# A unit of attention inputs loaded in the stage before it: single buffers make room in a four-stage kernel

## The chip, the cores and the metric

The kernel runs on one core of one Trainium2 chip. The metric is the device time in microseconds (us) of one execution, taken as the median of several runs. Engines are named as in the profile: PE is TensorE, DVE is VectorE, ACT is ScalarE, POOL is GpSimd, and SP is SyncE, which here issues all DMAs.

## The reference

Two layers over x of shape 4 x 2048 x 256, each with an attention part and a second part that both read the layer norm of x and are both added to x:

```python
xn = _layernorm(x)
x = x + recurrence(xn) + routed_attention(xn)          # 4 of 16 heads of width 64, chosen per sequence
xn = _layernorm(x)
x = x + causal_attention(xn) + channel_mix(xn)
# causal_attention: 16 heads of width 16
Q, K, V = xn @ W_q + b_q, xn @ W_k + b_k, xn @ W_v + b_v
attn = softmax(mask(Q K^T / 4));  out = (attn V) @ W_o + b_o
# channel_mix
xr = mu_r * xn + (1 - mu_r) * xn_prev;  xk = mu_k * xn + (1 - mu_k) * xn_prev
out = sigmoid(xr W_r^T) * (relu(xk W_k^T)^2 W_v^T)
```

## The kernel before, in words

The program is a row of stages, each an own block of engine programs with a barrier behind it: `recurrence`, `route`, `project0`, `attend0` (first attention), `between` (the middle stage), `attend1` (second attention), `close`. Buffers on chip belong to a stage and are freed at its end.

`between` goes over 16 blocks of 512 tokens (`NBLK` = 16, four blocks to a sequence, `QB` = 4). For each it sums x, the first attention's output projection and the recurrence; takes the layer norm; and forms Q, K, V and the channel mix. The products for Q, K and V are made from a high and a low part of both factors. Q and K leave as a high part (`hi`, written by ACT, L1196) and a low part (`lo`, written by DVE in `split`, L1267), V leaves through `vs` (DVE, L1295), the residual through `total` (DVE, L1320). `hi`, `lo`, `vs` and the mixed inputs `mix` have two buffers each, used in turn (`s.slot`). PE makes, for each block, Q (into `even_ps`), K (into `odd_ps`), the mix's key product (L1105, into `even_ps`, after DVE has read Q there), V, the gate product and the mix's value product (both L1113). The layer norm of the next block runs in between.

SP's program in `between` holds, per block t: the three loads of block t+2; the stores of `hi` (2 DMAs) and `lo` (2) to the DRAM tensor `parts1`; four stores of `vs` to `v1`; one store of `total` to `base`. All wait on the engine's semaphore first, in this order. ACT waits ahead of `hi` of block t, and DVE ahead of `lo`, until the stores of block t-2 have landed (`parts_out`, L1189, L1273). `pipelined` (L70 ff.) unrolls the loop: the first and last blocks are straight-line code, the rest a loop of four.

`attend1` goes over 16 units of (sequence, group of four heads); a unit reads only its own sequence. A unit's inputs are `qs`, `ks` (each from six DMAs of 256 KB to 16 partitions: the parts high, low, high and high, high, low) and `v` (one DMA of 1 MB). They have two buffers. SP's `load` (L1449) issues the 13 DMAs of unit t+1 at the start of its pass over unit t. PE's `pair` (L1498) makes the scores from which DVE takes the row maxima (`part`, L1626), 44 pairs ahead of the scores that ACT exponentiates (L1526, L1575); a row of maxima goes into `qs` by four small DMAs (L1470). Rows 32 to 63 and 96 to 127 of `ks` must hold ones where no load writes, which DVE sets first:

```python
# SyncE and TensorE of attend1 wait for these three
for w in range(W):
    e.memset(ks[w * HALF + HALF // 2:(w + 1) * HALF].bitcast(F32), 1.0).then_inc(consts, 1)
e.memset(peak[:], 0.0).then_inc(consts, 1)
```

Of the kernel before, what the change touches and what calls it, by code (L numbers as in the profile page):

```python
# [15 lines left out]
P = 128  # L16
# [12 lines left out]
LOWEST = -3.0e38  # L29

# [929 lines left out]
def between(nc, x, o0, yT, W_o0, b_o0, Wq, Wk, Wv, bq, bk, bv, b_o1, W_r, W_k, W_v, mu_r, mu_k, ident, parts1, v1, base, passed):  # L960
# [10 lines left out]
    HV = 2 * DH1  # L971
    with ExitStack() as ctx:
# [3 lines left out]
        whole, w_hi, w_lo = sb("whole", [P, 3, C, D]), sb("w_hi", [P, 3, C, D], F32R), sb("w_lo", [P, 3, C, D], F32R)  # L976
        natural = sb("natural", [P, 3, C, D])
# [19 lines left out]
        vs = sb("vs", [P, 2, S, H1, HV])  # L997
# [14 lines left out]
        hi_ready, lo_ready = sem("hi_ready"), sem("lo_ready")  # L1012
        rectified, squared, squashed = sem("rectified"), sem("squared"), sem("squashed")
        vs_ready, gated, total_ready = sem("vs_ready"), sem("gated"), sem("total_ready")
        parts_out, vs_out, total_out = sem("parts_out", 2), sem("vs_out", 2), sem("total_out")
# [5 lines left out]
        def _(e):  # L1021
            for w, v in ((wo, W_o0), (whole[:, 0], Wq), (whole[:, 1], Wk), (whole[:, 2], Wv)):
                e.dma_start(w[:] if w is wo else w, v.rearrange("(c p) h -> p c h", p=P)).then_inc(weights_in, 16)
# [10 lines left out]
            def body(at):  # L1034
# [9 lines left out]
                if cur is not None:  # L1044
                    s = cur
                    for a, (ready, tile) in enumerate(((hi_ready, hi), (lo_ready, lo))):
                        e.wait_ge(ready, (s.t + 1) * 4)
                        for r in range(2):
                            e.dma_start(at_step(parts_v, s.b)[s.q, a, r], tile[:, s.slot, 2 * r:2 * r + 2].bitcast(F32))\
                                .then_inc(parts_out[s.slot], 16)  # L1050
                    e.wait_ge(vs_ready, s.t + 1)
                    for g in range(H1 // G1):
                        e.dma_start(at_step(v1_v, s.b)[s.q, g],
                                    vs[:, s.slot, :, g * G1:(g + 1) * G1].rearrange("p s h e -> p s (h e)")).then_inc(vs_out[s.slot], 16)
# [4 lines left out]
            for slot in range(2):  # L1059
                e.wait_ge(parts_out[slot], 16 * STORES * NBLK // 2)  # L1060
                e.wait_ge(vs_out[slot], 16 * (H1 // G1) * NBLK // 2)
# [3 lines left out]
        def _(e):  # L1065
# [50 lines left out]
            def body(at):  # L1116
# [29 lines left out]
                if cur is not None:  # L1146
# [5 lines left out]
                    columns(even_ps, turned_w[:, 1], mix[:, s.slot, 1], kf_ready)  # L1152
# [3 lines left out]
                    tokens(even_ps, mix[:, s.slot, 0], turned_w[:, 0], r_ready)  # L1156
# [15 lines left out]
        def _(e):  # L1172
# [7 lines left out]
            def body(at):  # L1180
# [6 lines left out]
                if cur is not None:  # L1187
                    s, t = cur, cur.t
                    wait(e, parts_out[s.slot], s.turn * 16 * STORES)  # L1189
                    for o in range(4):  # L1190
# [5 lines left out]
                        e.activation(hi[:, s.slot, o], src, ACT.Identity, bias=bias[:, o:o + 1]).then_inc(hi_ready, 1)  # L1196
# [57 lines left out]
        def _(e):  # L1254
# [7 lines left out]
            def split(s, o):  # L1262
# [4 lines left out]
                e.scalar_tensor_tensor(out=lo[:, s.slot, o], in0=src, scalar=bias[:, o:o + 1], in1=hi[:, s.slot, o].bitcast(F32),  # L1267
                                       op0=ALU.add, op1=ALU.subtract).then_inc(lo_ready, 1)

            def body(at):  # L1270
                nxt, cur = at(1), at(0)
                if cur is not None:
                    wait(e, parts_out[cur.slot], cur.turn * 16 * STORES)  # L1273
                    split(cur, 0)
                    split(cur, 1)
# [14 lines left out]
                if cur is not None:  # L1290
# [3 lines left out]
                    wait(e, vs_out[cur.slot], cur.turn * 16 * (H1 // G1))  # L1294
                    e.tensor_tensor(vs[:, cur.slot, :, :, 0:DH1],  # L1295
# [26 lines left out]
                if nxt is not None:  # L1322
# [11 lines left out]
                    wait(e, r_ready, s.t - 1)  # L1334
                    wait(e, mixed, s.t * 2 * C)
                    for n in range(2):
                        if n > 0:
                            e.wait_ge(mixed, s.t * 2 * C + C)
                        for c in range(C):
                            e.tensor_scalar(share[:, n, c], xs[:, s.slot, c, 0:BLOCK], nu[:, n, c:c + 1], None, ALU.mult)\  # L1340
                                .then_inc(shared, 1)
                        for c in range(C):
                            e.wait_ge(shared, (s.t * 2 + n) * C + c + 1)
                            e.scalar_tensor_tensor(out=mix[:, s.slot, n, c], in0=xs[:, s.slot, c, 1:],
                                                   scalar=mu[:, n, c:c + 1], in1=share[:, n, c],
# [5 lines left out]
def attend1(nc, parts1, v1, o1, ident, pick, later, passed):  # L1351
# [11 lines left out]
    Q_PARTS, K_PARTS = (0, 1, 0), (0, 0, 1)  # L1363
# [60 lines left out]
    parts_v = parts1.rearrange("a r b (g u w d) n -> (b g) a r w d u n", g=H1 // G1, u=U, w=W)  # L1424
    o1_v = o1.rearrange("(b q s p) (g e) -> b g q p s e", b=B, p=P, s=S, g=H1 // G1)

    with ExitStack() as ctx:
        sb, pb, sem = names(nc, ctx, "attend1")
        qs, ks = sb("qs", [P, 2, U, T], F32R), sb("ks", [P, 2, U, T], F32R)
        v = sb("v", [P, 2, KT, G1 * HV])  # L1430
# [8 lines left out]
        consts, unit_in = sem("consts"), sem("unit_in", 2)  # L1439
# [8 lines left out]
        def _(e):  # L1448
            def load(s):  # L1449

                wait(e, pv_done, (s.t - 1) * NG)
                for r, (tile, order) in enumerate(((qs, Q_PARTS), (ks, K_PARTS))):
                    for n, a in enumerate(order):
                        for w in range(W):
                            first = w * HALF + n * DH1
                            e.dma_start(tile[first:first + DH1, s.slot].bitcast(F32), at_step(parts_v, s.t)[a, r, w])\
                                .then_inc(unit_in[s.slot], 16)
                e.dma_start(v[:, s.slot], at_step(v1, s.t)).then_inc(unit_in[s.slot], 16)

            def body(at):  # L1460
                if at(1) is not None:
                    load(at(1))
                for g in range(NG):
                    for _, t, n, rides in pairs_at(at, g):
                        for kind, q, s in rides:
                            e.wait_ge(item_read, number(t, n) + 1)
                            if kind == "peak":
                                for h in range(G1):
                                    m = h % W * HALF + R
                                    e.dma_start(qs[m:m + 1, s.slot, h // W, q * BLOCK:(q + 1) * BLOCK].bitcast(F32)  # L1470
# [7 lines left out]
            e.wait_ge(consts, 3)  # L1478
# [5 lines left out]
        def _(e):  # L1484
            def pair(s, t, n, rides):
# [4 lines left out]
                if s is not None:  # L1490
# [5 lines left out]
                    for w in (1, 0):  # L1496
                        rows = slice(w * HALF, w * HALF + R)
                        mm = e.matmul(bank[:, w, 0:width], qs[rows, s.slot, u_, tile:tile + P],  # L1498
                                      ks[rows, s.slot, u_, kc * BLOCK:kc * BLOCK + width], start=True, stop=(kc < q))
# [18 lines left out]
            def score(s, g, h):  # L1518
# [3 lines left out]
                if kt == 0 and h == 0:  # L1522
# [3 lines left out]
                e.matmul(score_ps[:, x % BANKS, off:], ks[rows, s.slot, h // W, kt * P:(kt + 1) * P],  # L1526
                         qs[rows, s.slot, h // W, q * BLOCK + off:(q + 1) * BLOCK], start=True, stop=True)\
                    .then_inc(scores_ready, 1)

            def pv(s, g):  # L1530
# [7 lines left out]
                for h in range(G1):  # L1538
                    mm = e.matmul(pv_ps[h * HV:(h + 1) * HV, off:], v[:, s.slot, kt, h * HV:(h + 1) * HV],  # L1539
# [20 lines left out]
            e.wait_ge(consts, 3)  # L1560
# [29 lines left out]
        def _(e):  # L1590
            def body(at):
# [20 lines left out]
        def _(e):  # L1612
            for w in range(W):
                e.memset(ks[w * HALF + HALF // 2:(w + 1) * HALF].bitcast(F32), 1.0).then_inc(consts, 1)
            e.memset(peak[:], 0.0).then_inc(consts, 1)
            e.wait_ge(consts, 3)
# [138 lines left out]
def program(nc, out, x, Wa, Wx, ba, bx, Lam, Wq0, bq0, Wk0, bk0, Wv0, bv0, Wr0, br0, Wo0, bo0,  # L1755
# [13 lines left out]
    with ExitStack() as ctx:  # L1769
# [6 lines left out]
        with nc.sbuf_tensor("program_xnT", [P, C, B * T], F32) as xnT:  # L1776
# [4 lines left out]
        between(nc, x, o0, yT, Wo0, bo0, Wq1, Wk1, Wv1, bq1, bk1, bv1, bo1, W_r, W_k, W_v, mu_r, mu_k,  # L1781
                ident[:], parts1, v1, base, passed)
        attend1(nc, parts1, v1, o1, ident[:], pick[:], later[:], passed)
# [16 lines left out]
```

## Time and profile before

| | us |
|---|---|
| median of 3 runs | 4147.28 |
| lowest and highest | 4140.88, 4157.58 |
| the profiled execution | 4155.63 |
| its span, first to last instruction | 4153.9 |
| PE busy | 3756.8 (90%) |
| DVE busy | 2937.8 (71%) |
| ACT busy | 2251.1 (54%) |
| `between`, first DMA issue to last | 1718.8 to 2185.2 |
| `attend1`, first instruction to PE's last | 2190.2 to 4058 |

The profile comes from one execution; the stages are told apart by the lines of the instructions. Where the text says "at 2185", it is microseconds from the start of the span.

### The profile page before, as it was taken

The numbers are of one execution on the slowest core, as the hardware profiler recorded it, in microseconds if no ns is written. First come the engines' busy times: TensorE is split into PE (matmuls) and PEld (weight loads), VectorE is DVE, ScalarE is ACT, GpSimd is POOL, SyncE is SP. The second block draws the span as 40 slices with busy tenths as digits, with TensorE's granted clock in tenths as the row PEclk, the third lists the DMA queues.
The fourth block names the chain that finished last, engine by engine and source line by source line (L and its number), as shares of the span: only waits on it lengthen the run. The fifth ranks groups of instructions, "written<-read, shape, count | busy, mean of one in ns | idle before, by whom it ended". The sixth has DMA issues, their size and how long they took to land. (4 is left out here: it accounts for less than half of the span.)

```text
span 4153.9 us, 78702 instructions
## 1 busy us (share of the span) xinstructions
PE 3756.8 (90%) x24496; PEld 2111.4 (51%) x24496; DVE 2937.8 (71%) x4030; ACT 2251.1 (54%) x4267; POOL 1437.3 (35%) x1842
## 2 busy tenths in 40 slices
PE   7666799999999999699993999999999999999998
PEld 3265355555555555488771444444444444444436
DVE  7744888878788886266665877777777777877731
ACT  6732345545455555334330766666666666766661
POOL 1100477777777777533320111111111111111110
PEclk9888799999999999799995999998899999989978
DMA  4358101101101100256554233333333333322207
GB/s 137 113 193 297 51 10 58 57 9 60 57 9 57 60 9 6 75 183 203 198 176 61 32 47 47 47 46 48 47 48 46 48 48 48 47 28 38 35 6 247
DMA packets 252831, 314.65 MB, mean 76 GB/s; under 512 B 65914, under 2 KB 193018, under 8 KB 240122
## 3 DMA queue, kind: packets, MB, share of 16 engines
q1 hardware_dynamic: 252410, 309.43, 28.9%
q8 instruction: 216, 3.54, 0.4%
q14 instruction: 205, 1.68, 0.2%
HBM read 166.11 MB, written 134.22 MB: 72 GB/s over the span
## 5 line engine op out<-in xcount | busy, mean ns | idle before, releaser
L1626 DVE TENSOR_REDUCE attend_part<-attend_item_ps 128x2 f32<-128x1024 f32 (+3 forms) x1280 | 1300.4, 1060 | 405.7 <-PE attend_item_ps L1498 270.7
L1575 ACT ACTIVATE attend_probs<-attend_score_ps 128x512 f32<-128x512 f32 (+3 forms) x2560 | 1179.2, 540 | 666.8 <-PE attend_score_ps L1526 663.9
L861 POOL TENSOR_TENSOR attend_sum_p<-attend_sum_p,attend_probs 128x512 f32<-128x512 f32 x640 | 886.3, 1412 | 231.8 <-ACT attend_probs L835 225.2
L835 ACT ACTIVATE attend_probs<-attend_score_ps,attend_scale_u 128x512 f32<-128x512 f32 x1024 | 625.1, 684 | 582.2 <-PE attend_score_ps L750 576.3
L1526 PE MATMUL attend_score_ps<-attend_qs,attend_ks 49*128 49x512 f32 (+3 forms) x2560 | 789.8, 469 | 68.8 <-DMA attend_qs<-attend_row 39.0
L1606 POOL TENSOR_SCALAR_AFFINE_SELECT attend_probs<-attend_probs 128x128 f32<-128x128 f32 x1024 | 290.5, 292 | 1591.4 <-ACT attend_probs L1575 1572.3
L884 DVE TENSOR_REDUCE attend_part<-attend_item_ps 128x1 f32<-128x512 f32 x1024 | 657.2, 685 | 122.7 <-PE attend_item_ps L760 117.8
L1498 PE MATMUL attend_item_ps<-attend_ks,attend_qs 48*128 48x512 f32 (+3 forms) x2560 | 621.3, 433 | 98.0 <-DMA attend_v<-v 54.6
L1526 PEld LDWEIGHTS attend_score_ps<-attend_qs,attend_ks 49*128 49x128 f32 x2560 | 346.9, 199 | 664.0 <-ACT attend_probs L1575 486.9
L1539 PE MATMUL attend_pv_ps<-attend_probs,attend_v 128*32 128x512 f32 (+3 forms) x5120 | 655.2, 586 | 3.2 <-ACT attend_probs L1575 2.3
L1498 PEld LDWEIGHTS attend_item_ps<-attend_ks,attend_qs 48*128 48x128 f32 x2560 | 371.2, 204 | 219.8 <-DVE attend_part L1626 122.6
L773 PE MATMUL attend_pv_ps<-attend_probs,attend_v 128*64 128x512 f32 x2048 | 468.2, 599 | 0.0
L760 PE MATMUL attend_item_ps<-attend_k_hi,attend_q_hi 64*128 64x512 f32 x1024 | 263.7, 480 | 55.9 <-DVE attend_part L884 28.7
L773 PEld LDWEIGHTS attend_pv_ps<-attend_probs,attend_v 128*64 128x64 f32 x2048 | 135.8, 137 | 252.4 <-issue 200.7
L750 PE MATMUL attend_score_ps<-attend_q_hi,attend_k_hi 64*128 64x512 f32 x1024 | 239.1, 445 | 6.7 <-issue 3.6
L750 PE MATMUL attend_score_ps<-attend_minus,attend_unit_row 64*128 64x512 f32 x1024 | 214.4, 401 | 0.0
L750 PE MATMUL attend_score_ps<-attend_q_hi,attend_k_lo 64*128 64x512 f32 x1024 | 213.5, 399 | 0.0
L750 PE MATMUL attend_score_ps<-attend_q_lo,attend_k_hi 64*128 64x512 f32 x1024 | 212.7, 398 | 0.0
L1504 PE MATMUL attend_item_ps<-program_later,program_pick 64*128 64x128 bf16 x2048 | 206.1, 233 | 0.0
L760 PEld LDWEIGHTS attend_item_ps<-attend_k_hi,attend_q_hi 64*128 64x128 f32 x1024 | 121.1, 195 | 165.4 <-DVE attend_part L884 125.6
L861 POOL TENSOR_TENSOR attend_sum_p<-attend_probs 128x512 f32<-128x512 f32 x64 | 80.8, 1284 | 324.7 <-ACT attend_probs L835 324.7
L1539 PEld LDWEIGHTS attend_pv_ps<-attend_probs,attend_v 128*32 128x32 f32 x5120 | 104.1, 111 | 156.1 <-ACT attend_probs L1575 88.2
(204 smaller groups left out, 4202.3 us busy)
## 6 DMA issues: line engine op xcount, KB each, us to landing
attend_v<-v SPq DMA_DIRECT2D x24, 1024.0 KB, 22.9
attend_qs<-parts SPq DMA_DIRECT2D x96, 256.0 KB, 8.9
attend_ks<-parts SPq DMA_DIRECT2D x96, 256.0 KB, 18.7
qk_hi<-project_hi SPq DMA_DIRECT2D x32, 512.0 KB, 4.2
qk_lo<-project_lo SPq DMA_DIRECT2D x32, 512.0 KB, 5.4
parts<-between_hi SPq DMA_DIRECT2D x32, 512.0 KB, 3.4
parts<-between_lo SPq DMA_DIRECT2D x32, 512.0 KB, 4.4
v<-between_vs SPq DMA_DIRECT2D x64, 256.0 KB, 3.0
```

The lines of the kernel that those rows point to most:

```text
L750: mm = e.matmul(score_ps[:, y % BANKS], lhs, rhs, start=(n == 0), stop=(n == 3))
L760: e.matmul(item_ps[:, slot], q_hi[rows, s.side, s.q * BLOCK + j * P:s.q * BLOCK + (j + 1) * P], k_hi[rows, s.side, kc * BLOCK:(kc + 1) * B ...
L773: mm = e.matmul(pv_ps[w * DH0:(w + 1) * DH0, :], v[:, s.side, x, w * DH0:(w + 1) * DH0], probs[:, x % RING, w], start=(x == 0), stop=(x == ...
L835: e.activation(probs[:, x % RING, w], score_ps[:, (x * W + w) % BANKS], ACT.Exp, scale=scale_u[:, s.side, w:w + 1]).then_inc(exp_done, 1)
L861: e.tensor_tensor(sum_p[:, s.slot, w], a, probs[:, x % RING, w], ALU.add).then_inc(added_p, 1)
L884: e.tensor_reduce(part[:, w, x // QB, x % QB:x % QB + 1], item_ps[:, slot], AX.X, ALU.max).then_inc(item_read, 1)
L1498: mm = e.matmul(bank[:, w, 0:width], qs[rows, s.slot, u_, tile:tile + P], ks[rows, s.slot, u_, kc * BLOCK:kc * BLOCK + width], start=True, ...
L1526: e.matmul(score_ps[:, x % BANKS, off:], ks[rows, s.slot, h // W, kt * P:(kt + 1) * P], qs[rows, s.slot, h // W, q * BLOCK + off:(q + 1) * ...
L1539: mm = e.matmul(pv_ps[h * HV:(h + 1) * HV, off:], v[:, s.slot, kt, h * HV:(h + 1) * HV], probs[:, (g * G1 + h) % RING, off:], start=(kt == ...
L1575: e.activation(probs[:, x % RING, off:], score_ps[:, x % BANKS, off:], ACT.Exp, scale=DH1 ** -0.5).then_inc(exp_done, 1)
L1606: e.affine_select(out=tile, in_=tile, compare_op=ALU.is_ge, fill=0.0, base=0, pattern=[[1, P]], channel_multiplier=-1).then_inc(masked, 1)
L1626: last = e.tensor_reduce(part[:, u_ * W:(u_ + 1) * W, j, kc], bank[:, :, 0:width], AX.X, ALU.max)
```

## The change

Buffers for one unit of the second attention (`qs`, `ks`, `v`: 40 KB on each partition) and its two load semaphores are created ahead of `between` and given to both stages. `attend1` uses them as its buffers for even units and makes only those for odd units itself.

To hold them, `between` gives up: the second buffer of `hi`, `lo`, `vs` and `mix`; half of `share`; and the own tiles of the weights `whole` and `natural`, which now lie in `lo` and `hi`. ACT, DVE wait ahead of `hi`, `lo` and `vs` of block t for the stores of block t-1 rather than t-2, and ahead of `mix` DVE waits for the gate product of the block before.

The load moves to a function `load_unit`. In `between`, SP issues unit 0's load (13 DMAs) after the store of `total` of block 13, the first block of the straight-line end. POOL sets the ones in the early `ks` at the start of `between`, once the weights are in, ahead of its own work. In `attend1`, POOL sets the ones of the second buffer, SP waits for them only ahead of unit 1's load, and PE and DVE wait only for `peak`.

```diff
-        whole, w_hi, w_lo = sb("whole", [P, 3, C, D]), sb("w_hi", [P, 3, C, D], F32R), sb("w_lo", [P, 3, C, D], F32R)
-        natural = sb("natural", [P, 3, C, D])
+        w_hi, w_lo = sb("w_hi", [P, 3, C, D], F32R), sb("w_lo", [P, 3, C, D], F32R)
...
-        share = sb("share", [P, 2, C, BLOCK])
-        mix = sb("mix", [P, 2, 2, C, BLOCK])
-        hi, lo = sb("hi", [P, 2, 4, BLOCK], F32R), sb("lo", [P, 2, 4, BLOCK], F32R)
+        share = sb("share", [P, C, BLOCK])
+        mix = sb("mix", [P, 2, C, BLOCK])
+        hi, lo = sb("hi", [P, 4, BLOCK]), sb("lo", [P, 4, BLOCK])
+
+        natural, whole = (tile[:, 0:3].rearrange("p n (c d) -> p n c d", c=C) for tile in (hi, lo))
...
-        vs = sb("vs", [P, 2, S, H1, HV])
+        vs = sb("vs", [P, S, H1, HV])
...
                     e.dma_start(at_step(base_v, s.t), total[:]).then_inc(total_out, 16)
+                    if isinstance(s.t, int) and s.t == NBLK - 3:
+
+                        e.wait_ge(parts_out, 16 * STORES * QB)
+                        e.wait_ge(vs_out, 16 * (H1 // G1) * QB)
+                        e.wait_ge(ones_ready, 2)
+                        load_unit(e, 0, first_qs, first_ks, first_v, parts1, v1, unit_in[0])
...
-                    wait(e, parts_out[s.slot], s.turn * 16 * STORES)
+                    wait(e, parts_out, t * 16 * STORES)
...
             e.memset(vs[:], 1.0).then_inc(prepared, 1)
+            e.wait_ge(prepared, 3)
+            for w in range(2):
+                rows = slice(w * P // 2 + P // 4, (w + 1) * P // 2)
+                e.memset(first_ks[rows].bitcast(F32), 1.0).then_inc(ones_ready, 1)
+            e.wait_ge(ones_ready, 2)
...
-                    wait(e, parts_out[cur.slot], cur.turn * 16 * STORES)
+                    wait(e, parts_out, cur.t * 16 * STORES)
...
-                    wait(e, vs_out[cur.slot], cur.turn * 16 * (H1 // G1))
+                    wait(e, vs_out, cur.t * 16 * (H1 // G1))
...
-                    wait(e, r_ready, s.t - 1)
+                    wait(e, r_ready, s.t)
...
+def load_unit(e, t, qs, ks, v, parts1, v1, arrived):
+
+
+    half = P // 2
+    parts_v = parts1.rearrange("a r b (g u w d) n -> (b g) a r w d u n", g=H1 // G1, u=G1 // 2, w=2)
+    for r, (tile, order) in enumerate(((qs, Q_PARTS), (ks, K_PARTS))):
+        for n, a in enumerate(order):
+            for w in range(2):
+                first = w * half + n * DH1
+                e.dma_start(tile[first:first + DH1].bitcast(F32), at_step(parts_v, t)[a, r, w]).then_inc(arrived, 16)
+    e.dma_start(v[:], at_step(v1, t)).then_inc(arrived, 16)
...
+                if isinstance(s.t, int) and s.t == 1:
+                    e.wait_ge(ones_ready, W)
+                load_unit(e, s.t, qs[s.slot], ks[s.slot], v[s.slot], parts1, v1, unit_in[s.slot])
...
-                if at(1) is not None:
+                if at(1) is not None and not (isinstance(at(1).t, int) and at(1).t == 0):
                     load(at(1))
...
-            e.wait_ge(consts, 3)
+            e.wait_ge(consts, 1)
...
         @block.gpsimd
         def _(e):
+            for w in range(W):
+                e.memset(ks[1][w * HALF + HALF // 2:(w + 1) * HALF].bitcast(F32), 1.0).then_inc(ones_ready, 1)
+            e.wait_ge(ones_ready, W)
+
...
-            for w in range(W):
-                e.memset(ks[w * HALF + HALF // 2:(w + 1) * HALF].bitcast(F32), 1.0).then_inc(consts, 1)
             e.memset(peak[:], 0.0).then_inc(consts, 1)
-            e.wait_ge(consts, 3)
+            e.wait_ge(consts, 1)
```

## Rows read from the trace of the kernel before

**Rows 1.** The page's head.
```profile
span 4153.9 us, 78702 instructions
```

**Rows 2.** The waits: engine, line, released by; total us, times, longest.
```profile
PE attend_item_ps L1498 <- DMA attend_v<-v: 54.6, 1, 54.6
```

**Rows 3.** Timeline, end of `between` to PE's first product of `attend1`: start, us, engine, instruction.
```profile
2185.21 0.37 SPq L1056 DMA_DIRECT2D base<-between_total  x1
2190.24 6.88 DVE L1614 MEMSET attend_ks<- 32x8192 f32 x1 [5.06 <-issue]
...
2205.86 0.17 DVE L1615 MEMSET attend_peak<- 128x128 f32 x1
2206.05 2.68 SPq L1456 DMA_DIRECT2D attend_qs<-parts  x6
...
2211.57 0.42 SPq L1458 DMA_DIRECT2D attend_v<-v  x1
...
2237.31 0.47 PE L1498 MATMUL attend_item_ps<-attend_ks,attend_qs 48*128 48x128 f32 x2 [54.65 <-DMA attend_v<-v]
```

**Rows 4.** Windows: stretch, length, busy of PE, PEld, DVE, ACT, POOL; clock, DMA share, GB/s.
```profile
2182.00:2183.00 1.00, 0.66 (x4) 0.23 (x2) 0.30 (x1) 0.00 (x0) 0.00 (x0) 1.00 0.00 0
...
2185.00:2186.00 1.00, 0.00 (x0) 0.00 (x0) 0.18 (x1) 0.00 (x0) 0.00 (x0) 0.50 0.00 0
...
2212.00:2220.00 8.00, 0.00 (x0) 0.00 (x0) 0.00 (x0) 0.00 (x0) 0.00 (x0) 0.50 1.06 120
```

**Rows 5.** Timeline of `between`, blocks 13 (base store), 14 (stores) and 15.
```profile
2138.12 0.37 SPq L1056 DMA_DIRECT2D base<-between_total  x1
2146.99 0.89 SPq L1049 DMA_DIRECT2D parts<-between_hi  x2
2148.41 1.49 SPq L1049 DMA_DIRECT2D parts<-between_lo  x2
...
2162.74 0.69 ACT L1196 ACTIVATE between_hi<-between_even_ps,between_bias 128x512 fp32r<-128x512 f32 x1 [3.34 <-PE between_even_ps L1082]
...
2166.45 0.40 PE L1082 MATMUL between_odd_ps<-between_xs_lo,between_w_hi 128*128 128x512 f32 x1
2167.74 1.41 DVE L1267 SCALAR_TENSOR_TENSOR between_lo<-between_even_ps,between_bias,between_hi 128x512 fp32r<-128x512 f32 x2
2169.20 3.70 PE L1105 MATMUL between_even_ps<-between_mix,between_turned_w 128*128 128x512 f32 x8 [2.36 <-DVE between_lo L1267]
```

**Rows 6.** Windows, the stretch in which block 14's parts leave.
```profile
2147.00:2154.00 7.00, 7.00 (x39) 5.38 (x38) 2.71 (x7) 3.89 (x4) 3.18 (x2) 1.00 0.78 301
```

**Rows 7.** Timeline of `attend1`: a load, the small DMAs behind it, and who waits.
```profile
2389.86 2.68 SPq L1456 DMA_DIRECT2D attend_qs<-parts  x6
...
2397.57 2.43 SPq L1470 DMA_DIRECT2D attend_qs<-attend_row  x4
...
2421.06 1.22 PE L1526 MATMUL attend_score_ps<-attend_qs,attend_ks 49*128 49x512 f32 x3 [3.50 <-DMA attend_qs<-attend_row]
```

**Rows 8.** DMA issues: count, KB each, median us to landing.
```profile
parts<-between_lo SPq DMA_DIRECT2D x32, 512.0 KB, 4.4
```

**Rows 9.** Timeline, start of `between`: POOL and DVE.
```profile
1718.86 3.51 POOL L1223 MEMSET between_vs<- 128x4096 f32 x1
...
1732.02 0.17 DVE L1256 TENSOR_SCALAR between_nu<-between_mu 128x4 f32<-128x4 f32 x1 [16.06 <-DMA between_bias_v<-in_L_attn_b_v]
...
1733.64 2.35 POOL L1232 TENSOR_TENSOR between_x_bias<-between_xin,between_bo 128x1024 f32<-128x1024 f32 x1 [11.27 <-DMA between_xin<-in_L_attn_x]
...
1751.12 1.22 DVE L1282 TENSOR_TENSOR between_x<-between_x_ps,between_x_bias 128x1024 f32<-128x1024 f32 x1 [11.28 <-issue]
```

**Rows 10.** Windows, stretches in which PE's clock comes back (columns as in rows 4).
```profile
1742.00:1746.00 4.00, 2.88 (x9) 2.51 (x10) 0.00 (x0) 2.35 (x3) 0.00 (x0) 0.50 0.41 131
1746.00:1750.00 4.00, 4.00 (x20) 3.47 (x19) 0.00 (x0) 0.00 (x0) 0.00 (x0) 0.74 0.00 0
...
2428.00:2440.00 12.00, 11.88 (x72) 5.40 (x69) 7.74 (x7) 7.32 (x15) 0.00 (x0) 0.74 0.00 0
```

More of the change, by code:

```diff
@@ L29 @@
 LOWEST = -3.0e38
+Q_PARTS, K_PARTS = (0, 1, 0), (0, 0, 1)
 class Step:
@@ L957, in _, with between @@
             pipelined(e, n_blocks, 2 * QB, body, ahead=2)
-def between(nc, x, o0, yT, W_o0, b_o0, Wq, Wk, Wv, bq, bk, bv, b_o1, W_r, W_k, W_v, mu_r, mu_k, ident, parts1, v1, base, passed):
+def between(nc, x, o0, yT, W_o0, b_o0, Wq, Wk, Wv, bq, bk, bv, b_o1, W_r, W_k, W_v, mu_r, mu_k, ident, parts1, v1, base, early, passed):
     x_v = x.rearrange("b (q s p) d -> (b q) p s d", p=P, s=S)
@@ L971, in between @@
     HV = 2 * DH1
+    first_qs, first_ks, first_v, unit_in = early
     with ExitStack() as ctx:
@@ L1021, in _ @@
         def _(e):
-            for w, v in ((wo, W_o0), (whole[:, 0], Wq), (whole[:, 1], Wk), (whole[:, 2], Wv)):
-                e.dma_start(w[:] if w is wo else w, v.rearrange("(c p) h -> p c h", p=P)).then_inc(weights_in, 16)
+            for w, v in ((wo[:], W_o0), (whole[:, 0], Wq), (whole[:, 1], Wk), (whole[:, 2], Wv)):
+                e.dma_start(w, v.rearrange("(c p) h -> p c h", p=P)).then_inc(weights_in, 16)
             for n, v in enumerate((W_r, W_k, W_v)):
@@ L1155, in body @@
                     e.wait_ge(rectified, t + 1)
-                    tokens(even_ps, mix[:, s.slot, 0], turned_w[:, 0], r_ready)
+                    tokens(even_ps, mix[:, 0], turned_w[:, 0], r_ready)
                 if nxt is not None:
@@ L1343, in body, with attend1 @@
                             e.wait_ge(shared, (s.t * 2 + n) * C + c + 1)
-                            e.scalar_tensor_tensor(out=mix[:, s.slot, n, c], in0=xs[:, s.slot, c, 1:],
-                                                   scalar=mu[:, n, c:c + 1], in1=share[:, n, c],
+                            e.scalar_tensor_tensor(out=mix[:, n, c], in0=xs[:, s.slot, c, 1:],
+                                                   scalar=mu[:, n, c:c + 1], in1=share[:, c],
                                                    op0=ALU.mult, op1=ALU.add).then_inc(mixed, 1)
             pipelined(e, NBLK, 4, body)
-def attend1(nc, parts1, v1, o1, ident, pick, later, passed):
+def load_unit(e, t, qs, ks, v, parts1, v1, arrived):
[7 more added lines that the diff above has]
+    e.dma_start(v[:], at_step(v1, t)).then_inc(arrived, 16)
+def attend1(nc, parts1, v1, o1, ident, pick, later, early, passed):
     units = B * H1 // G1
@@ L1780, in program @@
         attend0(nc, qk_hi, qk_lo, v0, gates, o0, ident[:], passed)
-        between(nc, x, o0, yT, Wo0, bo0, Wq1, Wk1, Wv1, bq1, bk1, bv1, bo1, W_r, W_k, W_v, mu_r, mu_k,
-                ident[:], parts1, v1, base, passed)
-        attend1(nc, parts1, v1, o1, ident[:], pick[:], later[:], passed)
+        with ExitStack() as inner:
+            sb, _, sem = names(nc, inner, "first")
+            early = (sb("qs", [P, G1 // 2, T], F32R), sb("ks", [P, G1 // 2, T], F32R), sb("v", [P, KT, G1 * 2 * DH1]),
+                     sem("unit_in", 2))
+            between(nc, x, o0, yT, Wo0, bo0, Wq1, Wk1, Wv1, bq1, bk1, bv1, bo1, W_r, W_k, W_v, mu_r, mu_k,
+                    ident[:], parts1, v1, base, early, passed)
+            attend1(nc, parts1, v1, o1, ident[:], pick[:], later[:], early, passed)
         close(nc, o1, base, Wo1, out, ident[:])
```

52 lines of the change are left out of this document (21 added, 31 removed).

## The prediction, made before the changed kernel was run

> **What bounds the kernel now.** I read the page's head first for the span [rows 1], then the list of waits. PE is busy 90% of the span, so I looked for the stretches in which it is not. Nearly all of its waits are shorter than 5 us; one stands out, 54.6 us ahead of the first product of the second attention, put down to the load of `v` [rows 2]. The timeline shows what fills it [rows 3]. The last store of the middle stage is issued at 2185.21. DVE starts its first instruction of the new stage at 2190.24 (landing of that store, barrier, start of the code). Two memsets of 6.88 us and one of 0.17 follow; only then, at 2206.05, does SP issue the first of 13 loads, and PE starts at 2237.31. So 47.1 us lie between DVE's first instruction and PE's first: 15.8 us of memsets, 31.3 us of load. The reader is to see that the two are in series and that nothing else runs (no engine busy, DMA share 1.06, 120 GB/s) [rows 4].
>
> **What is removed.** The early load and the ones leave this series. PE's first product then needs DVE's `peak` memset alone. DVE would reach it at 2190.24, as the first memset is reached now, and it is done 0.17 us later. PE's own code has so far had 50 us to arrive; DVE's first instruction shows what an engine pays without that, some 2 us at most, as its 5.06 us hold the landing and the barrier too [rows 3]. I take 1 us, bounds 0 and 2. PE starts at about 2191.4 rather than 2237.3: **45.9 us gained** (bounds 45 and 47), if the middle stage ends when it does now.
>
> **What the early load costs where it goes.** SP issues it behind block 13's `base` store, at 2138.5. The issue itself takes 5.9 us (2206.05 to 2211.99 in [rows 3]), so SP is free at 2144.4, before block 14's `hi` store, at 2146.99 [rows 5]. SP loses nothing. The waits ahead of the load are for four blocks' stores and for POOL's ones, all long done.
>
> The queue does lose. How long does the load hold it? From first issue to use it took 31.3 us with an idle chip [rows 3]. In the middle of `attend1`, issued at 2389.86, with the engines busy, small row DMAs put in the queue at 2397.57 are not usable until 2421.06, 31.2 us after the load's first issue [rows 7]. So two things: the load takes 31 us whatever runs beside it, and a DMA put behind it on SP's queue lands when the load has passed. A small one doesn't overtake.
>
> The Trainium skill ("SBUF — State Buffer", The DMA setup-cost knee) fits a DMA as 2 us plus its bytes over 436 GB/s; for this load's 4.2 MB that is an estimate of 11.6 us, it would be over by 2150, and the sum would stay at 45.9 us. The rows show 120 GB/s, and the same page's port table, with 104 GB/s for a destination of 16 partitions, is the part that agrees; by it the sum is the one worked out here.
>
> Now blocks 14 and 15. The load starts moving behind 0.5 MB of `base` (1.3 to 1.7 us, at the 386 GB/s that [rows 6] gives for its busy time or the 301 of the whole stretch) and ends at about 2138.5 + 31.3 + 0.5 to 1.5, so near 2170.5 for the data. Block 14's four stores of parts, 2.1 MB, are issued from 2146.99 and so lie behind it. Alone they keep the DMA engines busy for 0.78 x 7.00 = 5.5 us [rows 6]. They end near 2176, and with some 1 us to the semaphore near 2176.7.
>
> Before, ACT waited at `hi` of block 15 for block 13's stores. Now it waits for block 14's. It wrote the first `hi` at 2162.74 [rows 5]; it now can't before 2176.7, 14 us later. Part of this is slack: DVE took `lo` only at 2167.74, because it was mixing inputs, and PE stood idle for it until 2169.20 [rows 5]. In the new order: `hi` 0 at 2176.7 to 2177.4, then DVE's first two `lo`, 1.41 us, to 2178.8, then PE's L1105. PE is **9.6 us late** (2178.8 against 2169.2). The third and fourth `hi` and `lo` stay ahead of the V product. Queued behind ACT's wait are only the four `hi` and the relu, behind DVE's the `lo`; the mixing that stands ahead of it in DVE's order isn't held.
>
> The second price is the clock. PE ends K at 2166.85 and now waits about 12 us. In the rows, PE's last work ends within 2182 to 2183, at a clock of 1.00 (2.4 GHz), and over 2185 to 2186 the granted clock is 0.50 (1.2 GHz) [rows 4]. PE has 13.5 us of work left in block 15 (2169.2 to 2182.7). At half clock throughout that costs 13.5 us more. But the clock comes back on the way. In the first block PE is busy 2.9 of 4 us at 0.50, then 4 us solid at a mean of 0.74, so back near 1748, after about 5 us of work. In `attend1` PE resumes at 2421.06 after a wait and the mean is 0.74 over 2428 to 2440, so back near 2434, after 13 us [rows 10, 7]. Each us at half clock gives half of it away: 2.5 to 6.5 us. I take **4 us**, nearer the first, since its work is the same solid products.
>
> **What costs nothing, and its cover.** The other new waits of `between` repeat 14 times, so their slack matters. Block 14's last parts store is issued by 2149.9 and lands 4.4 us later, at 2154.3 [rows 5, 8]; block 15's first `hi` is at 2162.74 [rows 5]. Slack 8.4 us, and the blocks of the loop repeat the pattern. Beyond it each block would be late by the difference. `vs` has more, some 20 us. The `mix` wait is for a gate product that PE makes before the value product for which DVE has already waited: no time. At the start POOL now waits for `nu` at 1732.02, then sets ones: two memsets of 4096 elements per partition; `vs` took 3.51 us for that length [rows 9]. So 7.0 us, to 1739.1, and `x_bias` moves from 1733.64 to 1739.1, ending at 1741.5. DVE needs it at 1751.12 [rows 9]. Cover 9.6 us. In `attend1`, POOL's two memsets (7 us) precede masks that come 46 us later. Unit 1's load stays where it is relative to PE.
>
> **Sum.** -45.9 + 9.6 + 4.0 = **-32.3 us**. The profiled execution, 4155.6 us with a span of 4153.9, would be 4123.3. It is 8.4 us above the median of the runs; applied to the median, 4147.3 - 32.3 = **4115 us**, 0.8% less. The forecast's own range: gain 25 to 38 us (wait of ACT plus or minus 3, clock 2.5 to 6.5, PE's start 0 to 2), 4109 to 4122.
>
> **Rivals.**
> *No stall: all 45.9 us stay.* The stores would have to pass the load, or the load go faster among them. For it: stores read all 128 partitions while the load writes 16, so the limits differ. Against: small row DMAs did not pass [rows 7]. Time 4101. Chance 0.14. The skill's "DMA: Bandwidth & Descriptors" (Queues, rings and completion order) says descriptors of one queue are consumed in ring order on each DMA engine, which is against this rival; the trace agrees, by the 2421.06 row.
>
> *A longer stall: the gain falls under 20 us.* Instruction code of the straight-line end has to come over the same DMA engines that the load fills, the two last blocks both run late, or block 14 too finds a late store. From 13.6 us of loss now, it takes 11.6 more. For it: 31 us at a DMA share of 1.06 leave nothing spare [rows 4]. Against: in `attend1` the engines went on beside such a load. Time about 4132. Chance 0.20.
>
> *Slower: the single buffers cost each block.* The mechanism is ACT's wait at `hi` for the block before, in blocks 1 to 14. It decides when parts stores land 8.4 us later than now, and outweighs the gain at 45.9 / 14 = 3.3 us per block, so at a landing of 16.1 us (4.4 + 8.4 + 3.3) where the row says 4.4 [rows 8]. At 5 us per block: 4147 + 70 - 46 = 4171. Chance 0.04.
>
> The forecast keeps 0.62. The bound of 0.5% is 20.7 us, about what a measurement here can tell from no change (the three runs spread over 16.7). Faster: 0.62 + 0.14 = 0.76; same 0.20; slower 0.04. The range takes in the rival without stall (4101, less 4 for the runs' spread) and most of the longer stall: 4097 to 4134.
>
> **What would show it.** PE's wait ahead of L1498 gone or below 10 us, with loads issued right after block 13's `base` store. ACT's `hi` of block 15 released by a DMA of parts, 14 us late against its block; PE's L1105 of block 15 idle for about 12 us before; clock 0.50 in that stretch. `hi` of blocks 1 to 14 still released by PE. From `base` of block 15 to PE's first product of `attend1` about 6 us instead of 52. The prediction is wrong if block 15's `hi` waits for PE as now (then 4101), or if DMAs release `hi` in the earlier blocks (then up to slower).

## The result, and the profile after

| | before | after |
|---|---|---|
| median of 5 runs, us | 4147.28 (4138.28 to 4157.58) | 4108.98 (4105.42 to 4117.08) |
| ratio | | 0.9916, 95% interval 0.9897 to 0.9935 |
| profiled execution, us | 4155.63, span 4153.9 | 4107.82, span 4106.1 |

The change makes the kernel 38.3 us faster (27 to 43 by the interval); 32.3 were predicted. 4108.98 us lies inside the range and at the edge of the forecast's own one (4109 to 4122): its gain was to be 25 to 38 us. The profiled executions are 47.8 us apart, so the place where the time went has to be read at the boundary of the stages, and not from the spans.

The timeline of the kernel after, on SP, from block 13's `base` store to block 15's (start, us, engine, instruction), answers to [rows 5]:

```profile
2137.71 0.37 SPq L1059 DMA_DIRECT2D base<-between_total  x1
2138.20 3.01 SPq L1373 DMA_DIRECT2D first_qs<-parts  x6
2141.26 2.75 SPq L1373 DMA_DIRECT2D first_ks<-parts  x6
2144.05 0.42 SPq L1374 DMA_DIRECT2D first_v<-v  x1
2146.58 0.91 SPq L1053 DMA_DIRECT2D parts<-between_hi  x2
2148.28 4.61 SPq L1053 DMA_DIRECT2D parts<-between_lo  x2
2153.40 19.82 SPq L1056 DMA_DIRECT2D v<-between_vs  x4
2173.26 2.16 SPq L1059 DMA_DIRECT2D base<-between_total  x1
```

The load stands where it was expected, and the stores of block 14 behind it. The timeline of all engines a little later shows what that holds up:

```profile
2175.67 1.27 ACT L1204 ACTIVATE between_hi<-between_even_ps,between_bias 128x512 fp32r<-128x512 f32 x2 [16.70 <-DMA parts<-between_lo]
...
2176.46 1.41 DVE L1280 SCALAR_TENSOR_TENSOR between_lo<-between_even_ps,between_bias,between_hi 128x512 fp32r<-128x512 f32 x2 [9.06 <-ACT between_hi L1204]
...
2177.92 5.33 PE L1113 MATMUL between_even_ps<-between_mix,between_turned_w 128*128 128x512 f32 x8 [11.51 <-DVE between_lo L1280]
...
2195.52 0.37 SPq L1059 DMA_DIRECT2D base<-between_total  x1
...
2198.88 0.17 DVE L1637 MEMSET attend_peak<- 128x128 f32 x1 [3.39 <-PEq L974]
2199.09 0.47 PE L1518 MATMUL attend_item_ps<-first_ks,first_qs 48*128 48x128 f32 x2 [6.12 <-DVE attend_peak L1637]
```

Read it downwards. ACT's `hi` of block 15 now waits for a DMA, DVE's `lo` for ACT, PE for DVE. But PE's first product of the new stage starts 3.57 us after the last `base` store, where it took 52.1 us [rows 3]. The windows of the kernel after (length; busy of PE, PEld, DVE, ACT, POOL; clock, DMA share, GB/s) answer to [rows 4] and [rows 6]:

```profile
2148.00:2153.00 5.00, 5.00 (x32) 4.18 (x31) 1.10 (x2) 3.65 (x4) 2.60 (x2) 1.00 1.07 123
2168.00:2171.00 3.00, 0.00 (x0) 0.00 (x0) 0.00 (x0) 0.00 (x0) 0.00 (x0) 1.00 1.01 401
2171.00:2176.00 5.00, 0.00 (x0) 0.00 (x0) 0.00 (x0) 0.33 (x1) 0.00 (x0) 0.50 1.08 378
2178.00:2181.00 3.00, 3.00 (x4) 1.43 (x5) 1.19 (x2) 0.09 (x1) 0.00 (x0) 0.50 1.03 386
2181.00:2183.00 2.00, 2.00 (x6) 0.76 (x4) 0.00 (x0) 0.00 (x0) 0.00 (x0) 0.94 1.05 409
```

The first row is the load beside a working PE: 123 GB/s with the DMA engines counted as full, as on the idle chip. From 2168 the stores that were held move at about 400. Meanwhile, until ACT resumes at 2175.67, no compute engine has anything to do, and the clock falls to 0.50. It is back soon after 2181.

To compare kernels I use three lengths that don't depend on where a span began: from the issue of block 13's `base` store to that of block 15 (the end of `between`), from there to PE's first product of `attend1` (the handover), and from that product to the end of the span. The first two are the times printed in the timelines, subtracted.

| us | end of `between` | handover | sum | rest |
|---|---|---|---|---|
| before | 47.1 | 52.1 | 99.2 | 1916.6 |
| after | 57.8 | 3.6 | 61.4 | 1907.0 |

The sum falls by 37.8 us, and the medians by 38.3. That they agree so closely is partly luck, as the interval of the medians goes from 27 to 43. Block 13's store itself is issued at 2138.12 before and 2137.71 after, so the work ahead of it took the same time.

The rest is 9.6 us shorter. It isn't part of the gain as far as the medians can tell: here and in x1, x2 and x4 below, the medians fall by 38.3, 51.7, 42.2 and 40.2 us where the sums fall by 37.8, 48.5, 45.6 and 38.1. Nor is the start of `attend1` where the two kernels differ. Over the first 100 us from PE's first product the mean clock is 0.72 and 0.73, and PE gets through 568 and 572 products (before, then after):

```profile
2237.31:2337.31 100.00, 85.75 (x568) 40.88 (x568) 86.02 (x98) 37.48 (x82) 9.10 (x32) 0.72 0.32 46
```

```profile
2199.09:2299.09 100.00, 85.21 (x572) 40.85 (x573) 85.95 (x98) 37.44 (x82) 15.85 (x34) 0.73 0.32 46
```

They part later, where PE's waits for the small row DMAs change from one execution to the next: 39.0 us in sum before, 25.9 after, and 35.1 in x4, which is the changed kernel once more. I take the 9.6 us for the spread of one execution. One order is left unexplained: before, x3 and x7, in which PE stands idle longest ahead of `attend1`, have the longest rest of the nine kernels with the same `attend1`, with one profile each.

### The profile page after: what moved, and what is told of

Same layout as the page of the kernel before. It is cut to its first block and busy times, and to the rows that moved or that the text cites. A ratio compares the mean times of both kernels' runs of the same rounds, so it can differ in the third digit from the quotient of the medians.

```text
span 4106.1 us, 78708 instructions
## 1 busy us (share of the span) xinstructions
PE 3765.7 (92%) x24496; PEld 2117.9 (52%) x24496; DVE 2926.4 (71%) x4028; ACT 2251.5 (55%) x4267; POOL 1452.7 (35%) x1846
## 5 line engine op out<-in xcount | busy, mean ns | idle before, releaser
L1546 PE MATMUL attend_score_ps<-attend_qs,attend_ks 49*128 49x512 f32 (+3 forms) x1280 | 402.4, 480 | 43.4 <-DMA attend_qs<-attend_row 18.8
L1546 PE MATMUL attend_score_ps<-first_qs,first_ks 49*128 49x512 f32 (+3 forms) x1280 | 388.8, 462 | 10.5 <-DMA first_qs<-attend_row 7.1
L1546 PEld LDWEIGHTS attend_score_ps<-attend_qs,attend_ks 49*128 49x128 f32 x1280 | 177.2, 205 | 351.9 <-ACT attend_probs L1595 243.2
L1518 PE MATMUL attend_item_ps<-first_ks,first_qs 48*128 48x512 f32 (+3 forms) x1280 | 315.0, 444 | 32.3 <-DVE attend_part L1648 24.3
L1559 PE MATMUL attend_pv_ps<-attend_probs,attend_v 128*32 128x512 f32 (+3 forms) x2560 | 334.2, 597 | 0.0
L1559 PE MATMUL attend_pv_ps<-attend_probs,first_v 128*32 128x512 f32 (+3 forms) x2560 | 324.6, 582 | 3.8 <-ACT attend_probs L1595 2.5
L1546 PEld LDWEIGHTS attend_score_ps<-first_qs,first_ks 49*128 49x128 f32 x1280 | 171.7, 198 | 300.2 <-ACT attend_probs L1595 246.9
L1518 PE MATMUL attend_item_ps<-attend_ks,attend_qs 48*128 48x512 f32 (+3 forms) x1280 | 307.7, 424 | 15.2 <-DVE attend_part L1648 12.4
L1518 PEld LDWEIGHTS attend_item_ps<-first_ks,first_qs 48*128 48x128 f32 x1280 | 185.1, 208 | 100.0 <-DVE attend_part L1648 72.7
L1518 PEld LDWEIGHTS attend_item_ps<-attend_ks,attend_qs 48*128 48x128 f32 x1280 | 189.1, 201 | 70.1 <-DVE attend_part L1648 47.9
```

Source lines behind the costliest of these rows:

```text
L1518: mm = e.matmul(bank[:, w, 0:width], qs[s.slot][rows, u_, tile:tile + P], ks[s.slot][rows, u_, kc * BLOCK:kc * BLOCK + width], start=True, ...
L1546: e.matmul(score_ps[:, x % BANKS, off:], ks[s.slot][rows, h // W, kt * P:(kt + 1) * P], qs[s.slot][rows, h // W, q * BLOCK + off:(q + 1) * ...
L1559: mm = e.matmul(pv_ps[h * HV:(h + 1) * HV, off:], v[s.slot][:, kt, h * HV:(h + 1) * HV], probs[:, (g * G1 + h) % RING, off:], start=(kt == ...
```

## Experiments

All are compared with the kernel before on the same chip. Where no interval is given (x5, x6, x7) there is a single execution, and the argument rests on its lengths. The lengths:

| us | end of `between` | handover | sum | rest | time | ratio (95%) |
|---|---|---|---|---|---|---|
| x1 load split | 47.1 | 3.6 | 50.7 | 1910.8 | 4098.74 | 0.9885 (0.9858 to 0.9913) |
| x2 parts double | 49.6 | 4.0 | 53.6 | 1908.6 | 4108.31 | 0.9900 (0.9875 to 0.9925) |
| x3 not early | 47.1 | 34.3 | 81.4 | 1914.8 | 4130.84 | 0.9953 (0.9935 to 0.9970) |
| x4 changed again | 57.5 | 3.6 | 61.1 | 1906.8 | 4110.24 | 0.9911 (0.9889 to 0.9933) |
| x5 all double | 47.2 | 6.3 | 53.5 | 1900.3 | 4092.41 | |
| x6 other queue | 53.9 | 3.6 | 57.4 | 1904.5 | 4100.96 | |
| x7 late load | 60.4 | 7.7 | 68.1 | 1920.8 | 4128.59 | |
| x8 rows first | 47.0 | 5.3 | 52.4 | 1833.4 | 4025.47 | 0.9717 (0.9698 to 0.9737) |

The kernel before had a median of 4150.46 us beside x1 to x4, on one chip, and of 4145.18 beside x5 to x8, on another.

**x4, the changed kernel once more.**

> The changed kernel once more, as the yardstick on this chip and for the length of attend1. Its first profile had attend1 9.6 us shorter than the kernel before (from PE's first product to the end of the span 1907.0 against 1916.6 us). If that belongs to the change, it comes again in this profile and in those of the other three, all near 1907; if it is the spread of TensorE's clock from run to run, the five lie on both sides of 1912.

Sum 61.1 us, ratio 0.9911: the first result repeats. The rests of x1 to x4 are 1906.8 to 1914.8, which settles neither side of the question asked of them.

**x3, everything but the early load.** Single buffers and the early ones stay; unit 0 is loaded at the start of `attend1` as before.

```diff
-                    if isinstance(s.t, int) and s.t == NBLK - 3:
...
-                        load_unit(e, 0, first_qs, first_ks, first_v, parts1, v1, unit_in[0])
...
-                if at(1) is not None and not (isinstance(at(1).t, int) and at(1).t == 0):
+                if at(1) is not None:
                     load(at(1))
```

> The changed kernel without the early load: single buffers and the ones set early stay, unit 0 is loaded at the start of attend1. It separates the parts of the change. Theory (single buffers cost nothing in blocks 1 to 14, the ones are 15.8 us of the 47): between is as long as in the kernel before (last base store near 2185), PE's first product of attend1 at 2190 + 1 + 31 = 2221 instead of 2237, so 15 to 16 us faster than before, near 4131. Rival (single buffers cost something in each block): last base store late by that, up to no gain at all.

Timeline of x3, end of `between`:

```profile
2186.95 0.37 SPq L1059 DMA_DIRECT2D base<-between_total  x1
...
2190.21 2.68 SPq L1368 DMA_DIRECT2D first_qs<-parts  x6
2190.30 0.17 DVE L1632 MEMSET attend_peak<- 128x128 f32 x1 [3.39 <-PEq L974]
...
2221.24 0.48 PE L1513 MATMUL attend_item_ps<-first_ks,first_qs 48*128 48x128 f32 x2 [36.84 <-DMA first_v<-v]
```

Two things follow. The end of `between` is 47.1 us, as before, and so is the time from block 0's `base` store to block 13's. Block 0's store is issued at 1792.73 in the kernel before and at 1792.31 in the changed one, block 13's at 2138.12 and 2137.71. In x3:

```profile
1794.49 0.37 SPq L1059 DMA_DIRECT2D base<-between_total  x1
...
2139.88 0.37 SPq L1059 DMA_DIRECT2D base<-between_total  x1
```

It is 345.4 us in all three: the single buffers cost nothing. And the ones alone are worth 99.2 - 81.4 = 17.8 us of the sum (19.6 in the medians): the 15.8 us of memsets and about 2 us more, since DVE gets from the last store to `peak` sooner than it got to its first long memset [rows 3]. The load still takes 31.0 us from first issue to use. The early load, then, is worth 81.4 - 61.4 = 20.0 us more in the changed kernel.

**x1, the load split around block 14's stores.** The six DMAs of `qs` go where the whole load went; the seven of `ks` and `v` go behind block 14's stores, ahead of the wait for its `total`.

```diff
+                    if isinstance(s.t, int) and s.t == NBLK - 2:
+                        load_unit(e, 0, first_qs, first_ks, first_v, parts1, v1, unit_in[0], range(6, 13))
...
-                        load_unit(e, 0, first_qs, first_ks, first_v, parts1, v1, unit_in[0])
+                        load_unit(e, 0, first_qs, first_ks, first_v, parts1, v1, unit_in[0], range(0, 6))
```

> The changed kernel with the early load in two pieces: six DMAs of qs behind block 13's base store, the six of ks and the one of v behind block 14's vs stores, ahead of its base store. Same bytes, same single buffers. Queue theory (block 15's hi waits because block 14's stores of parts lie behind all 13 DMAs): the first piece takes 6 x 2.2 = 13 us and ends near 2153, the stores of parts land near 2159, before ACT wants them at 2162; its wait of 16.7 us goes, PE's L1113 of block 15 is on time, and the last base store is at about 2185 instead of 2195.5: 10 to 11 us faster than the changed kernel, near 4098. Rival (the price is that the load runs among the last blocks at all, by its traffic or by the arrival of their straight-line code): the load is still 30 us of DMA work among them, so half or more of the 10.7 us stays.

Timeline of x1:

```profile
2139.14 3.03 SPq L1376 DMA_DIRECT2D first_qs<-parts  x6
2147.52 2.44 SPq L1053 DMA_DIRECT2D parts<-between_hi  x2
...
2154.34 4.17 SPq L1056 DMA_DIRECT2D v<-between_vs  x4
2158.55 4.10 SPq L1376 DMA_DIRECT2D first_ks<-parts  x6
2162.70 0.42 SPq L1378 DMA_DIRECT2D first_v<-v  x1
...
2163.26 0.69 ACT L1206 ACTIVATE between_hi<-between_even_ps,between_bias 128x512 fp32r<-128x512 f32 x1 [3.34 <-PE between_even_ps L1092]
...
2185.75 0.37 SPq L1061 DMA_DIRECT2D base<-between_total  x1
...
2189.32 0.47 PE L1522 MATMUL attend_item_ps<-first_ks,first_qs 48*128 48x128 f32 x2 [6.11 <-DVE attend_peak L1641]
```

`hi` is released by PE again, the end of `between` is 47.1 us, and PE still starts 3.6 us after the last store. The same bytes, queue and buffers with another order lose nothing: the 10.7 us are the price of the order.

**x2, `hi` and `lo` double again,** all else as changed, so that ACT waits for block 13's stores.

```diff
-        hi, lo = sb("hi", [P, 4, BLOCK]), sb("lo", [P, 4, BLOCK])
+        hi, lo = sb("hi", [P, 2, 4, BLOCK]), sb("lo", [P, 2, 4, BLOCK])
...
-                    wait(e, parts_out, t * 16 * STORES)
+                    wait(e, parts_out[s.slot], s.turn * 16 * STORES)
```

> The changed kernel with two buffers for hi and lo again (they fit beside the early unit), the load whole and in its place. Queue theory: ACT's wait at hi of block 15 is for block 13's stores and goes; what is left behind the load is vs: block 14's vs stores land near 2178 and DVE writes vs of block 15 at 2175, so a wait of 2 to 4 us there. Last base store near 2187 to 2189 instead of 2195.5, so 7 to 9 us faster, near 4101. Rival (traffic or code): 2195 as in the changed kernel.

The end of `between` falls from 57.5 to 49.6 us, with the stores as late as ever. What is left is the next single buffer in the same position, as DVE's row of x2 says:

```profile
2179.91 1.22 DVE L1310 TENSOR_TENSOR between_vs<-between_odd_ps,between_bias_v 128x1024 f32<-128x1024 f32 x1 [9.65 <-DMA v<-between_vs]
```

The medians of x2 and x4 differ by only 1.9 us where the sums differ by 7.5; six runs each that range over 25 and 13 us don't resolve that, so for x2 the boundary is the evidence and the time isn't.

**x5, `vs` double as well.** The room comes from laying `share` over `ff`, with two waits for it.

```diff
-        share = sb("share", [P, C, BLOCK])
...
+        share = ff[:].rearrange("p (c j) d -> p c (j d)", c=C)
-        vs = sb("vs", [P, S, H1, HV])
+        vs = sb("vs", [P, 2, S, H1, HV])
```

> The changed kernel with two buffers for hi, lo and vs (the room comes from letting share lie in ff, with a wait each way), the load whole and in its place. Queue theory: neither hi nor vs of block 15 waits for a DMA; of the stores stuck behind the load only block 14's base store still matters, which total of block 15 waits for; it lands near 2183 to 2184, as total is wanted. From block 13's base store to block 15's 47.1 to 48 us (changed kernel 57.8, parts alone doubled 49.6, before 47.1). Rival (the load's traffic or the code's arrival costs something whatever the buffers): over 49.

Neither `hi` nor `vs` waits for a DMA any more, and the end of `between` is 47.2 us. The handover grows to 6.3: the stage's end now meets the late stores. So the stall at the end of `between` was two waits for block 14's stores.

**x6, the load on GpSimd's queue,** issued by POOL in the last block's pass; `unit_in` gets a third semaphore for it.

```diff
+                    if isinstance(s.t, int) and s.t == NBLK - 1:
...
+                        load_unit(e, 0, first_qs, first_ks, first_v, parts1, v1, unit_in[2])
```

> The changed kernel, single buffers, the whole load issued by POOL on its own queue, at block 14 behind POOL's x_bias of block 15 (near 2137), so at nearly the same time. If the price is order in SP's one queue, the stores of parts now share the DMA engines with the load instead of standing behind it: they take two to three times as long but land before or near 2165, and from block 13's base store to block 15's it is 47 to 51 us. If the price is that the 16 DMA engines are full whoever issues, the stores still come 25 to 30 us late and it stays at 57 or more. POOL may be late for the square of relu of block 14 (wanted at 2150.8) if its 13 issues take more than 1 us each.

Timeline of x6:

```profile
2136.06 3.31 POOL L1371 DMA_DIRECT2D first_qs<-parts  x6
2137.23 0.37 SPq L1059 DMA_DIRECT2D base<-between_total  x1
...
2146.10 0.89 SPq L1053 DMA_DIRECT2D parts<-between_hi  x2
...
2152.92 16.61 SPq L1056 DMA_DIRECT2D v<-between_vs  x4
...
2171.04 1.27 ACT L1198 ACTIVATE between_hi<-between_even_ps,between_bias 128x512 fp32r<-128x512 f32 x2 [12.53 <-DMA parts<-between_lo]
```

53.9 us is neither theory's number. The stores were issued from 2146.1 on a queue of their own and were usable only near 2171, 25 us later. Alone they are there some 7 us after the first issue (2146.99 to 2154.3, [rows 5] and [rows 8]). Its windows say what they met:

```profile
2142.00:2146.00 4.00, 4.00 (x19) 3.02 (x18) 3.81 (x9) 1.30 (x2) 1.12 (x3) 1.00 1.18 231
2150.00:2155.00 5.00, 5.00 (x30) 4.32 (x29) 3.22 (x6) 2.73 (x3) 4.14 (x2) 1.00 1.02 129
2155.00:2160.00 5.00, 4.63 (x25) 3.79 (x24) 0.36 (x2) 3.09 (x5) 2.30 (x2) 1.00 1.00 170
2165.00:2168.00 3.00, 0.96 (x5) 0.43 (x3) 1.96 (x4) 0.00 (x0) 0.00 (x0) 1.00 1.00 398
```

Over 2150 to 2155 all traffic together moves at 129 GB/s, as for the load alone, though stores are waiting on the other queue; over 2155 to 2160 it is 170, so some of the stores move beside the load; near the load's end it is 398. The 231 just behind block 13's `base` store shows that a store can move beside the load faster than that. So order within SP's queue is not the whole cause: with a second queue only 3.9 of 10.7 us come back. The load was also issued earlier here, 1.2 us ahead of block 13's `base` store where it was 0.5 us behind it, so up to 1.7 of the 3.9 may be that. The DMA share of 1.00 fits the reading that load and stores need the same DMA engines, but why the stores get so little of them isn't shown, and ACT's queue wasn't tried.

**x7, the load one block later,** behind block 14's `base` store: if a load holds the block behind it, it is now block 15's turn.

```diff
-                    if isinstance(s.t, int) and s.t == NBLK - 3:
+                    if isinstance(s.t, int) and s.t == NBLK - 2:
```

> The changed kernel with the load one block later, behind block 14's base store (near 2163). Queue theory: block 14's stores are ahead of it and hi of block 15 is on time; block 15's stores of parts, vs and base stand behind the load, which ends near 2195, so the stage ends when they have landed, near 2195 + 5.5 + 3 + 2 = 2206. Last base store issued near 2186 to 2188, but PE's first product of attend1 17 to 21 us after it instead of 3.6, at 2206 to 2209: 7 to 10 us later than in the changed kernel. Rival (only a wait inside a block costs, stores at the end are free): 2190.

PE starts at 2206.13, where 2206 to 2209 were expected. But the last `base` store, expected at 2186 to 2188, went out at 2198.39, so the handover is 7.7 us and not 17 to 21:

```profile
2163.64 3.01 SPq L1373 DMA_DIRECT2D first_qs<-parts  x6
...
2177.40 20.95 SPq L1056 DMA_DIRECT2D v<-between_vs  x4
...
2183.78 1.22 DVE L1333 SCALAR_TENSOR_TENSOR between_total<-between_ff,between_x_bias 128x1024 f32<-128x1024 f32 x1
...
2198.39 2.70 SPq L1059 DMA_DIRECT2D base<-between_total  x1
```

`total` was ready at 2185.0, and its store went out 13.4 us later: SP itself was stuck in issuing four stores, for 20.95 us. The same line took 19.82 us in the changed kernel, where nothing stood behind it that mattered.

**x8, the same order in `attend1`.** [rows 7] show row DMAs behind a load there too. x8 is x1 with the load of the next unit issued behind the first four row DMAs of a pass instead of ahead of them.

```diff
-                if at(1) is not None and not (isinstance(at(1).t, int) and at(1).t == 0):
-                    load(at(1))
+                coming = at(1)
+                if coming is not None and isinstance(coming.t, int) and coming.t == 0:
+                    coming = None
...
+                                if coming is not None:
+                                    load(coming)
+                                    coming = None
```

> The split load of x1_load_split, and in attend1 the same reasoning applied to each unit: SP issues unit t+1's load behind the first four small row DMAs of its pass over unit t instead of ahead of them. In the changed kernel they are put in the queue 8 us after the load's first DMA and are usable 31 us after it, and PE waits for them 10 times for 25.9 us in all, after which TensorE's granted clock is 0.50 for up to 13 us. Queue theory: these waits go (under 5 us in all) and part of the half-clock stretches with them; 26 us of waits and 2 to 6 us of clock at each of some 13 places: 40 to 90 us faster than x1_load_split, 4010 to 4060. Rival (PE's waits are filled by work it would wait for later anyway, as ACT or DVE bounds the unit): under 15 us.

Waits of PE for row DMAs (line, releaser: sum us, count, longest us), in the kernel before:

```profile
PE attend_score_ps L1526 <- DMA attend_qs<-attend_row: 39.0, 13, 4.1
```

And in x1:

```profile
PE attend_score_ps L1550 <- DMA attend_qs<-attend_row: 15.5, 6, 3.3
PE attend_score_ps L1550 <- DMA first_qs<-attend_row: 10.9, 3, 3.7
```

In x8 neither is left, and `attend1` is 77.4 us shorter. The waits are 26.4 us of that. The rest I read from the window over most of `attend1`, x1 first, then x8:

```profile
2490.00:3890.00 1400.00, 1328.14 (x10300) 632.68 (x10293) 1086.35 (x1273) 959.87 (x2088) 233.07 (x816) 0.91 0.28 43
```

```profile
2490.00:3890.00 1400.00, 1350.30 (x10673) 629.70 (x10671) 1113.77 (x1307) 999.98 (x2185) 241.36 (x848) 0.95 0.28 43
```

3.6% more matmuls in the same 1400 us, with PE busy 1.7% longer and the mean clock at 0.95 instead of 0.91. The clock goes with the missing waits; that it accounts for all the rest is argued from these two rows and not tried apart. x8 is the best version here: 2.8% below the kernel before, and 1.7% below x1 by the two ratios (0.9717/0.9885 = 0.983), which come from different chips.

## Why the prediction was right

The mechanism held: a series of waits removed, and a stall of about the forecast size put in its place. Two sizes and one step were wrong. Both sizes erred the same way, which is why 38.3 us came where 32.3 were forecast.

**The series.** 47.1 us of memsets and load are gone, as predicted, and PE's first product needs only `peak`. The handover was taken as 6.2 us (5.06 to DVE's first instruction, 0.17, and 1 for code); it is 3.6. That term was mis-sized by 2.6 us, outside its bounds on the good side: the 5.06 us were not the price of every first instruction of the stage. In x3 DVE reaches `peak` 3.35 us after the last store, in x1 PE starts 3.57 us after it. What the longer time before was spent on, no run shows.

**The stall in block 15.** Right in place, cause and size. ACT's `hi` came at 2175.67 (2176.7 predicted, in an execution that ran 0.4 us later), released by a DMA of parts, and PE's product at 2177.92, which is 9.1 us late against 9.6. x1 shows that the order causes it, x2 and x5 that it acts through the single buffers.

**The clock.** This is the term of the sum that was mis-sized on the side of the price. The clock did fall to 0.50 while PE waited, but was back soon after 2181. The end of `between` is 10.7 us longer, of which 9.1 are PE's start, so at most 1.6 us are the clock's, where the sum has 4, with 2.5 as its lower bound. PE's eight products of L1113 alone took 5.33 us where they took 3.70 [rows 5], which is these 1.6. The rows that the term came from [rows 10] are of other stretches; here the windows show 0.50 over 2178 to 2181 and a mean of 0.94 over 2181 to 2183, some 3.3 us after PE resumed.

The two sizes explain the difference between sum and measurement: 32.3 + 2.6 + 2.4 = 37.3, with 0.5 from the stall: 37.8.

**The covers.** They held. The waits of the kernel after (sum us, count, longest) name the DMA once, beside 30 releases by PE:

```profile
ACT between_hi L1204 <- PE between_even_ps L1090: 19.1, 30, 1.5
ACT between_hi L1204 <- DMA parts<-between_lo: 16.7, 1, 16.7
```

POOL's two memsets of ones took 7.07 us, `x_bias` began at 1738.72 and was needed at 1750.61. The 345.4 us from block 0's store to block 13's, the same before, after and in x3, bound the covers of those blocks together at nothing.

**"SP loses nothing"** was wrong. SP was free of the load's own issue at 2144.5 and issued block 14's parts in time, but was then held for 19.82 us in issuing the four `vs` stores. Block 14's `base` store went out behind them, at 2173.26, where it was issued at 2163.30 before. It shows no cost in this kernel, whose next `total` comes some 20 us later; x7 shows its price elsewhere.

**The rivals.** No stall: refuted, and even a queue of its own for the load would have made it only a little less. A longer stall: the loss is 10.7 us, not 25. With the load one block later it is 17.4 (x7's sum of 68.1 against x1's 50.7), more, but not that either. Slower by single buffers: by x3 they cost nothing, over blocks 1 to 13 and over the last two.

## What to carry to other kernels

A load that is moved under running work isn't free when it holds the transfers that the work depends on: list what is queued behind it for as long as it takes, find the wait that is due first, and try the load behind that one or in pieces around it. Then look for the same order elsewhere: the stall that stood out in the waits was 54.6 us and the change won 38; the waits of up to 4 us behind the later loads were small one by one, and the time fell by 73 when a few moved lines took them away. Where a stage's gain is a few tens of us, measure it at the stage's boundary, since the spread of the rest is of the same size.

## What the runs showed of the hardware

The load, 12 of whose 13 DMAs write 16 partitions each, takes 31 us and moves 120 GB/s on an idle chip and 123 beside busy engines, with the DMA engines counted as full. Stores of another queue get little beside it: on SP's queue they were usable 25 us after issue although the load was on GpSimd's, and all traffic together moved at 129 and then 170 GB/s, where stores alone move at about 400. It isn't a fixed limit, as 231 GB/s passed beside the same load a little earlier. I had expected a second queue either to free the stores or to change nothing; it gave back a third.

The Trainium skill, in "DMA: Bandwidth & Descriptors" (Back-pressure in remote DMA), states for transfers between cores that a saturated destination port clogs the path back to the source DMA engines and stalls their other queues too. By that mechanism x6's stores wait for the load in spite of their own queue. Here the transfers are all of one core: the 25 us agree, the 170 and 231 GB/s say that the stall is not complete, and no run shows that a port was saturated.

An engine that issues DMAs can be held by them: four `vs` stores behind the load took SP 19.82 us to issue, and 16.61 and 20.95 in x6 and x7, against 2.15 in the kernel before, and 4.17 in x1, where the 13 DMAs of the load weren't all ahead of them. Whatever stands behind them in that engine's order waits too, though it needs nothing of the load.
